# A four-layer model on 8 cores: the first layer's queries, keys and values projected for all 64 steps ahead of the recurrence, with the weight packs split and issued in another order

**Profiler page.** How to read it: one execution, slowest core, us unless ns; L and a number is a source line. 1 busy time by engine, 2 the same in 40 slices (tenths; PEclk the granted TensorE clock), 3 DMA queues, 4 the chain that set the end, 5 groups by cost and what they waited for, 6 DMA issues and landing times.

```text
span 495.9 us, 18273 instructions; the slowest of 8 cores (491.1 to 495.9 us)
## 1 busy us (share of the span) xinstructions
PE 391.8 (79%) x7780; PEld 264.3 (53%) x7780; DVE 267.1 (54%) x1057; ACT 162.1 (33%) x598; POOL 56.8 (11%) x183
## 2 busy tenths in 40 slices
PE   3477887797888888899989988886798856557897
PEld 2365455553544554566656554444687634344575
DVE  0321656647575566667765565664264456363554
ACT  2026343322434332323332233343215243262111
POOL 1550015240111010430012002000100000000000
PEclk9985999977899997869996679996579555995789
DMA  8200343333220000000000000000000000000000
GB/s 223 75 4 1 87 117 111 111 78 96 84 75 3 3 3 3 2 3 3 3 4 1 3 3 3 1 3 2 2 0 3 1 2 0 1 3 1 1 2 11
DMA packets 3825, 14.04 MB, mean 28 GB/s; under 512 B 544, under 2 KB 672, under 8 KB 3488
## 3 DMA queue, kind: packets, MB, share of 16 engines
q1 hardware_dynamic: 3744, 12.87, 9.3%
HBM read 12.73 MB, written 0.13 MB: 26 GB/s over the span
## 4 chain that ended last, share of the span: by engine, by line
PE 49%; DVE 25%; ACT 14%; issue 8%; DMA 2%; POOL 1%; POOLq 0%; SPq 0%; DVEq 0%
PE ps L828 5%; PE ps L822 5%; PE ps L839 4%; PE ps L859 4%; ACT l_p L893 4%; DVE l_uv L873 3%; DVE l_pt L882 3%; ACT l_tt L889 3%; PE ps L304 2%; DVE l_ct L875 2%; ACT l_tc L891 2%; DVE l_tt L874 2%; DVE l_nmax L880 2%; PE ps L1098 2%; DVE l_hm L878 2%
## 5 line engine op out<-in xcount | busy, mean ns | idle before, releaser
L822 PE MATMUL ps<-l_fill 128*128 128x384 bf16 x222 | 55.8, 369 | 0.8 <-ACT ln_r L186 0.4
L839 PE MATMUL ps<-l_cq,l_hm 128*4 128x64 f32 x512 | 20.2, 234 | 24.6 <-DVE l_hm L878 24.3
L893 ACT ACTIVATE l_p<-ps,l_nmax 128x65 f32<-128x65 f32 x64 | 20.4, 318 | 53.1 <-DVE l_nmax L880 52.9
L873 DVE SCALAR_TENSOR_TENSOR l_uv<-l_tt 128x64 f32<-128x64 f32 x64 | 16.3, 255 | 35.1 <-ACT l_tt L889 35.1
L896 ACT ACTIVATE l_y<-ps,l_rcp 128x32 f32<-128x32 f32 x64 | 18.5, 289 | 39.7 <-PE ps L859 38.1
L889 ACT ACTIVATE l_tt<-ps 128x96 f32<-128x96 f32 x64 | 16.1, 252 | 45.3 <-PE ps L828 45.1
L828 PE MATMUL ps<-pack_lstm,l_attn 128*4 128x128 f32 x504 | 27.6, 294 | 3.1 <-DVE l_attn L885 1.7
L822 PEld LDWEIGHTS ps<-l_fill 128*128 128x128 bf16 x222 | 19.8, 106 | 18.7 <-issue 10.7
L844 PE MATMUL ps<-pack_lstm,l_hm 128*32 128x128 f32 x512 | 29.4, 303 | 0.0
L814 PE MATMUL ps<-pack_lstm,xn 128*4 128x128 f32 x512 | 28.8, 302 | 0.3 <-DVE xn L193 0.3
L881 DVE TENSOR_TENSOR l_ch<-l_cw,ps 128x256 f32<-128x256 f32 x64 | 26.9, 421 | 3.0 <-PE ps L844 2.8
(11 more groups left out here) (393 smaller groups left out, 863.9 us busy)
## 6 DMA issues: line engine op xcount, KB each, us to landing
pack_moe<-in_moe SPq DMA_DIRECT2D x16, 433.0 KB, 3.7
pack_lstm<-in_lstm SPq DMA_DIRECT2D x1, 1634.5 KB, 15.0
pack_attn<-in_attn SPq DMA_DIRECT2D x1, 1048.5 KB, 8.5
pack_mid<-in_mid SPq DMA_DIRECT2D x2, 485.5 KB, 3.6
pack_mid<-in_mid SPq DMA_DIRECT2D x2, 485.0 KB, 3.7
pack_first<-in_first SPq DMA_DIRECT2D x1, 448.0 KB, 3.4
pack_ffn<-in_ffn SPq DMA_DIRECT2D x1, 402.5 KB, 9.1
out_x<-pack_first SPq DMA_DIRECT2D x1, 128.0 KB, 1.7
```

The lines of the kernel that those rows point to most:

```text
L822: nc.tensor.matmul(ps[:, SC, 128:128 + FILL], l_fill16[:, 0:128], l_fill16[:, 0:FILL], start=True, stop=True)
L839: mm = nc.tensor.matmul(score[32 * j:32 * j + B, 0:T], l_hm[:, cut(j, B)], l_cq[:, cut(j, T)], start=False, stop=True)
L873: nc.vector.scalar_tensor_tensor(l_uv[:, :, :], l_tt[:, 0:2, :], 1.0, l_tt[:, 2:5:2, :], ALU.add, ALU.mult).wait_op(l_tanh_ready, t + 1, G ...
L893: nc.scalar.activation(l_p[:, :], score, ACT.Exp, bias=l_nmax[:, :], accum_out=l_sum[:, :]).wait_op(l_max_ready, t + 1, GE).then_inc(l_exp ...
```

**Timings so far.**

- time, median of 3: 497.1 us
- span of the profiled execution: 495.9 us (core 5, the slowest; 491.1 to 495.9)
- mean granted TensorE clock of the cores: 0.831 to 0.855
- PE, DVE, ACT, POOL busy: 79%, 54%, 33%, 11%
- chain that ended last: PE 49%, DVE 25%, ACT 14%, issue 8%, DMA 2%
- pack DMAs: KB, us from issue to landing: first 448.0, 3.4; attn 1048.5, 8.5; ffn 402.5, 9.1; lstm 1634.5, 15.0
- ScalarE's eight copies of attended values, prologue: 2.0 us busy (256 ns each)
- L304 (projections) on the chain: 2% of the span

**Reference program.**

```python
def _L0_xattn_ref(q, k, v, Wq, bq, Wk, bk, Wv, bv, Wo, bo):
    ...
    Q = (q @ Wq.T + bq).reshape(b, h, s, d)
    K = (k @ Wk.T + bk).reshape(b, h, s, d)
    V = (v @ Wv.T + bv).reshape(b, h, s, d)
    attn = _topk_attention(Q, K, V, TOPK)
    out = attn.reshape(b, s, e)
    return out @ Wo.T + bo

def _topk_attention(Q, K, V, topk):
    scores = jnp.einsum('bhqd,bhkd->bhqk', Q, K) / jnp.sqrt(jnp.asarray(d, Q.dtype))
    topk_scores, topk_idx = jax.lax.top_k(scores, topk)
    probs = jax.nn.softmax(topk_scores, axis=-1)
    ...

def _L1_xattn_ref(x, context, W_ih, W_hh, b_ih, b_hh, Wq, Wout, b_out):
    def attend(h):
        q = h @ Wq.T
        scores = jnp.einsum('bc,bsc->bs', q, context)
        alpha = jax.nn.softmax(scores, axis=-1)
        ctx = jnp.einsum('bs,bsc->bc', alpha, context)
        return jnp.tanh(jnp.concatenate([ctx, h], axis=-1) @ Wout.T + b_out)
    def step(carry, x_t):
        h, c, attn = carry
        inp = jnp.concatenate([x_t, attn], axis=-1)
        gates = inp @ W_ih.T + b_ih + h @ W_hh.T + b_hh
        i, f, g, o = jnp.split(gates, 4, axis=-1)
        c = jax.nn.sigmoid(f) * c + jax.nn.sigmoid(i) * jnp.tanh(g)
        h = jax.nn.sigmoid(o) * jnp.tanh(c)
        out = attn_out = attend(h)
        return ((h, c, attn_out), out)
    ...

x = x + _L0_xattn_ref(_layernorm(x), ctx, ctx, ...)
x = x + _L0_ffn_ref(_layernorm(x), ...)
x = x + _L1_xattn_ref(_layernorm(x), ctx, ...)
...
```

**Modification.** K and Q, then V, are each projected once for all 64 steps: 64 matmuls of 64 columns into two PSUM banks, where there were 64 of 16, 64 of 16 and 64 of 32 columns. K is copied whole; of Q and V the part for steps 0 to 15 is copied first and the rest in a second copy. Nothing is projected in the recurrence. The attn pack is split in keys (K and Q weights) and attn (V and output weights), the lstm pack in setup and lstm. First, keys and attn are issued at once; setup after the K projection; lstm and then ffn after the first scores. The recurrence's context products (`l_pre_tensor`) move to other banks and ahead of `a1_turn_values`, VectorE takes half of the attended copies of the prologue, and GpSimd does the bias ahead of the scaling of weights.

```diff
--- before.py
+++ after.py
@@ -54,12 +54,12 @@
 
 PACKS = {
     "first": [("ident", 128, 128), ("centre", 128, 128), ("mean", 128, 128), ("x", 128, TOK), ("cT", 128, TOK)],
-    "attn": [("wq", 128, R * 32), ("wk", 128, R * 32), ("wv", 128, R * 32), ("wo", 128, 4 * 128),
-             ("bq", 128, R), ("bk", 128, R), ("bv", 128, R), ("bo", 128, 1)],
+    "keys": [("wk", 128, R * 32), ("wq", 128, R * 32), ("bk", 128, R), ("bq", 128, R)],
+    "attn": [("wv", 128, R * 32), ("wo", 128, 4 * 128), ("bv", 128, R), ("bo", 128, 1)],
     "ffn": [("u1", 128, RANK), ("v1", RANK, FF), ("u2", 128, FB * RANK), ("v2", RANK, D), ("b1", 128, FB), ("b2", 128, 1)],
-    "lstm": [("w_x", 128, 512), ("w_a", 128, 512), ("w_h", 128, 512), ("l_wq", 128, 128), ("wout_c", 128, 128),
-             ("wout_h", 128, 128), ("b_out", 128, 128), ("b_ih", 128, 512), ("b_hh", 128, 512), ("rowmask", 2, 4 * 32),
-             ("colmask", 2, T + 1), ("rowsel", 128, B)],
+    "setup": [("b_ih", 128, 512), ("b_hh", 128, 512), ("l_wq", 128, 128), ("wout_c", 128, 128), ("b_out", 128, 128),
+              ("rowmask", 2, 4 * 32), ("colmask", 2, T + 1), ("rowsel", 128, B)],
+    "lstm": [("w_x", 128, 512), ("w_a", 128, 512), ("w_h", 128, 512), ("wout_h", 128, 128)],
     "moe1": [("router1", 128, E), ("up1", 128, E * HID), ("gate1", 128, E * HID), ("down1", 128, E * HID),
              ("up1s", 128, HID), ("gate1s", 128, HID), ("down1s", 128, HID), ("rank", 128, E)],
     "mid": [("gw", 128, 3 * 2 * NH), ("gb", 128, 2 * NH), ("scale", 128, 1), ("headmean", 128, 128), ("headcentre", 128, 128),
@@ -286,64 +286,44 @@
         ROUNDS = [range(t0 // STEPS, t1 // STEPS) for t0, t1 in RANGE_0]
         A1_Q, A1_K, A1_V = 0, 1, 2
         A1_ORDER = (A1_K, A1_Q, A1_V)
-        A1_NEXT, A1_LAST = len(A1_ORDER), 2 * len(A1_ORDER)
-        A1_LAST_BANK = 6
-        A1_SC, A1_P, A1_OUT = 3, 3, 5
+        A1_BANKS = (0, 2, 0)
+        A1_COPIED = ((1, 0, T), (2, 0, T // 4), (3, T // 4, T), (4, 0, T // 4), (5, T // 4, T))
+        A1_ALL = len(A1_COPIED)
+        A1_SC, A1_P, A1_OUT = (4, 3, 3, 3), 3, 5
         A1_AV, A1_VT = (4, 7, 7, 7), (7, 6, 6, 6)
         (a1_proj_ready, a1_proj_copied, a1_scored, a1_vt_ready, a1_v_copied, a1_max_ready, a1_shifted, a1_exp_ready, a1_rcp_ready,
          a1_prob_ready, a1_turned, a1_pt_copied, a1_attended, a1_o_copied, a1_out_ready, a1_sum_ready) = [sem("a1_" + s) for s in (
              "proj_ready", "proj_copied", "scored", "vt_ready", "v_copied", "max_ready", "shifted", "exp_ready", "rcp_ready",
              "prob_ready", "turned", "pt_copied", "attended", "o_copied", "out_ready", "sum_ready")]
-        v8_zeroed, a1_rest_ready, a1_rest_copied = sem("v8_zeroed"), sem("a1_rest_ready"), sem("a1_rest_copied")
-
-        def a1_project_rows(bank, m, rows, t0, t1):
-
+        v8_zeroed = sem("v8_zeroed")
+
+        def a1_project(pe, order):
+
+            m, bank = A1_ORDER[order], A1_BANKS[order]
             src = xn if m == A1_Q else cT
-            for i, r in enumerate(rows):
+            for r in range(R):
                 for j in range(B):
-                    mm = nc.tensor.matmul(ps[32 * j:32 * j + 32, bank, cut(i, t1 - t0)], a1_w[m][:, r, :],
...
-            a1_project_rows(A1_LAST_BANK, A1_ORDER[e // 2], range(8 * (e % 2), 8 * (e % 2) + 8), *RANGE_0[2]).then_inc(a1_rest_ready, 1)
+                    mm = nc.tensor.matmul(ps[32 * j:32 * j + 32, bank + r // 8, cut(r % 8, T)], a1_w[m][:, r, :], src[:, cut(j, T)], start=True, stop=True)
+            mm.then_inc(a1_proj_ready, 1)
 
         def a1_scores(pe, h):
 
             if h == 0:
                 pe.wait_ge(a1_proj_copied, 2)
             else:
-                pe.wait_ge(a1_rest_copied, A1_NEXT if h == 1 else A1_NEXT + A1_LAST)
                 pe.wait_ge(ln_done, 3 if h == 1 else 5)
             for pr in range(2):
                 for g2 in range(2):
                     g = 4 * h + 2 * g2 + pr
                     for j in range(B):
                         part = slice(32 * j, 32 * j + 32)
-                        mm = nc.tensor.matmul(ps[64 * g2:64 * g2 + 64, A1_SC + j, cut(pr, 64)], a1_q8[part, g, :], a1_k8[part, g, :],
+                        mm = nc.tensor.matmul(ps[64 * g2:64 * g2 + 64, A1_SC[h] + j, cut(pr, 64)], a1_q8[part, g, :], a1_k8[part, g, :],
                                               start=True, stop=True)
             mm.then_inc(a1_scored, 1)
 
         def a1_turn_values(pe, h):
             if h == 0:
-                pe.wait_ge(a1_proj_copied, 3)
-            else:
-                pe.wait_ge(a1_rest_copied, A1_NEXT if h == 1 else A1_NEXT + A1_LAST)
+                pe.wait_ge(a1_proj_copied, 4)
             for g2 in range(2):
                 g = 4 * h + 2 * g2
                 mm = nc.tensor.transpose(ps[:, A1_VT[h], 128 + 128 * g2:256 + 128 * g2], a1_v8t[:, g:g + 2, :].rearrange("p a b -> p (a b)"), ident)
@@ -381,21 +361,14 @@
             if 3 in parts:
                 mm.then_inc(a1_out_ready, 1)
 
-        def a1_copy_rows(bank, m, first, n, t0, t1):
...
-            a1_copy_rows(A1_LAST_BANK, A1_ORDER[e // 2], 8 * (e % 2), 8, *RANGE_0[2]).wait_op(a1_rest_ready, A1_NEXT + e + 1, GE).then_inc(a1_rest_copied, 1)
+        def a1_copy(dve, which):
+
+            _, t0, t1 = A1_COPIED[which]
+            order = (which + 1) // 2
+            m, bank, groups = A1_ORDER[order], A1_BANKS[order], slice(t0 // 4, t1 // 4)
+            src = ps[:, bank:bank + 2, :].rearrange("p a (r g t) -> p (a r) g t", r=8, t=4)[:, :, groups, :]
+            dst = (a1_q8, a1_k8, a1_v8t)[m][:, groups, :].rearrange("p g (r t) -> p r g t", r=R)
+            nc.vector.tensor_tensor(dst, src, spread(spread(a1_b[m], 2, (t1 - t0) // 4), 3, 4), ALU.add).wait_op(a1_proj_ready, order + 1, GE).then_inc(a1_proj_copied, 1)
 
         def a1_count(h, half):
             return 1 if h == 0 else 2 * h + half
...
@@ -449,15 +422,15 @@
                 act.wait_ge(a1_attended, h)
             nc.scalar.copy(a1_pt[:, :, :].rearrange("p a b -> p (a b)"), ps[:, A1_P, :]).wait_op(a1_turned, h + 1, GE).then_inc(a1_pt_copied, 1)
 
-        def a1_copy_attended(act, h, copies):
-            act.wait_ge(a1_attended, h + 1)
+        def a1_copy_attended(engine, copy, h, copies):
+            engine.wait_ge(a1_attended, h + 1)
             for g in range(4):
                 for r in range(2):
                     if 2 * g + r not in copies:
                         continue
                     src = ps[32 * r:32 * r + 32, A1_AV[h], :].rearrange("p (n k g t) -> p n k g t", n=8, k=4, g=4)[:, :, :, g, :]
                     dst = a1_o[32 * g:32 * g + 32, :, cut(h, 64)].rearrange("p k (n q t) -> p q n k t", q=2, t=4)[:, r, :, :, :]
-                    nc.scalar.copy(dst, src).then_inc(a1_o_copied, 1)
+                    copy(dst, src).then_inc(a1_o_copied, 1)
 
         def a1_zero_gpsimd(pool):
             nc.gpsimd.memset(a1_v8[:, :, :, :], 0.0).then_inc(v8_zeroed, 1)
...
@@ -589,14 +560,14 @@
         def first_tensor(pe):
             t0, t1 = RANGE_0[0]
             a1_scores(pe, 0)
+            have(pe, "attn")
+            pe.wait_ge(a1_proj_copied, 1)
             a1_project(pe, A1_ORDER.index(A1_V))
+            pe.wait_ge(a1_shifted, 1)
+            l_pre_tensor(pe)
             a1_turn_values(pe, 0)
-            l_pre_tensor(pe)
-            a1_project_next(pe, 0)
             a1_turn_probs(pe, 0)
-            a1_project_next(pe, 1)
             a1_attend(pe, 0)
-            a1_project_next(pe, 2)
             a1_out(pe, 0, range(4))
             for which in (1, 2):
                 pe.wait_ge(x_done, done(0, which))
@@ -609,15 +580,16 @@
             n = B * (t1 - t0)
             a1_largest(dve, 0, 0)
             a1_shift(dve, 0, 0)
-            a1_copy_projected(dve, A1_ORDER.index(A1_V))
             a1_sums(dve, 0)
             a1_inverse(dve, 0)
             a1_normalise(nc.vector, 0, range(0, 4))
+            have(dve, "attn")
+            a1_copy(dve, 3)
             dve.wait_ge(v8_zeroed, 1)
             a1_values(dve, 0)
+            a1_copy(dve, 4)
             l_pre_vector(dve)
-            for e in range(A1_NEXT):
-                a1_copy_next(dve, e)
+            a1_copy_attended(dve, nc.vector.tensor_copy, 0, range(1, 8, 2))
             a1_add(dve, 0)
             ln_vector(dve, 1, n, xn_bt[:, :, t0:t1])
             yield from f2_vector(dve, EARLY, 0)
@@ -628,7 +600,7 @@
             n = B * (t1 - t0)
             a1_exps(act, 0)
             a1_copy_probs(act, 0)
-            a1_copy_attended(act, 0, range(8))
+            a1_copy_attended(act, nc.scalar.copy, 0, range(0, 8, 2))
             yield from ln_scalar(act, 0, 1, n, eps_ln)
             yield from f2_scalar(act, EARLY, 0)
             yield from ln_scalar(act, 0, 2, n, eps_ln)
@@ -696,20 +668,10 @@
                     a1_copy_probs(act, h)
                     for k, copies in enumerate((range(0, 2), range(2, 5), range(5, 8))):
                         yield u["o", h, k]
```

(71 more changed lines are left out.)

**Predicted.** The prediction took the chain through TensorE in the first 47 us, before the recurrence, as what the change acts on. Its terms, 3 + 3 + 2 - 1.5 + 1 = 7.5 us saved, led to 489.6 us, range 485.5 to 494.0 us.

**Outcome.** Change in run time: -1.6%.

The changed kernel takes 489.09 us (median of 4 runs, 488.62 to 489.67) against 497.47 us for the kernel before in the same comparison (496.35 to 498.03): a ratio of 0.984, 95% interval 0.981 to 0.988. The forecast was 489.6 us.

A forecast was written before the change was run, and what follows sets the result against it.

The forecast's parts named there:

- The stall of 4.55 us: Query projection before the recurrence: TensorE idles 4.55 us, read as instruction fetches queued behind pack transfers; 3 us counted as saved.
- Keys 3 us earlier: Start of the prologue: keys and queries no longer wait for the whole attention pack, about 3 us earlier.
- Projections: 15 to 35 ns per matmul record, 2 us saved: Prologue on TensorE: three wide projections at 2 to 4.5 us each replace six narrow ones (11.2 us); 2 us saved.
- VectorE's wide copies: Prologue: three copies of 768 or 1,024 columns take over 1 us each, partly beside TensorE; 1.5 us given back.
- Shared copies: Prologue: sharing ScalarE's eight copies (2.0 us) with VectorE saves 1 us.
- The sum: Whole prologue: 3 + 3 + 2 - 1.5 + 1 = 7.5 us saved.
- The recurrence: nothing: In the recurrence, removed projections (about 0.63 us on the chain at a few steps) give way to like-length fillers; nothing counted.
- The way to be slower: Fetches stall behind setup and late packs, 4.55 us each, wide projections cost 4.5 us or more: about 500 us; chance 0.03.

**Why the prediction was right, and where its parts were off.**

The time came out at 489.09 us where 489.6 us had been forecast, and the gain lies in the stretch that was named: ahead of the recurrence. Its cause was placed only partly right, and the closeness of the number is in part luck: two terms had the wrong sign against the kernel before, TensorE's clock was left out, and of the 8.4 us between the slowest cores of the two profiled executions only 5.7 us lie ahead of the recurrence, 2.7 us in stretches that the change leaves alone or hardly touches.

**Main cause.** Projecting all 64 steps at once halves the number of projection matmuls before the recurrence (192 in place of 384), and with them the blocks of instructions that TensorE must fetch. With the wide projections, their order and the shared copies, but the old packs, the kernel took 491.89 us and the recurrence began at 41.3 us on the mean core in place of 46.7, 5.4 of the 8.75 us that the whole change gained there. The direct proof is the reverse: the changed kernel with every projection matmul cut in two, the same columns in twice the matmuls, took 502.73 us and began the recurrence 13.6 us later, 8.0 us of it idle gaps between blocks and 5.4 us longer busy time. The trace shows fetches of 16 KB, seven before the recurrence in the kernel before and four in the changed one; to a starved TensorE they come 3.4 to 4.0 us apart, and a block of narrow matmuls runs in 1.9 us. The Trainium skill, "Runtime: NRT & Kernel Launch", section "Instruction fetch mechanics", has instructions arrive in blocks of 16 KiB, 256 instructions, and calls the cost of crossing into the next "mostly hidden". The size agrees with the packets here; the cost doesn't for small matmuls, with 6.7 us of gaps on the mean core before, and the measurement decides.

**The clock, which the forecast left out.** In the kernel before, TensorE ran at 1.2 GHz until 27.3 to 29.7 us; in the changed one the full 2.4 GHz sets in at 8.8 to 11.9 us. A wide projection takes 3.64 us at half the clock and 2.26 us at the full one. Three at half the clock would take 10.9 us, which is what the six narrow ones took, the last two of them at the full clock; so nearly all that was saved in matmul time, 2.8 us on the mean core, came with the clock. It rose while the first two wide projections ran, in each of the five kernels that have them. In the three kernels with narrow or halved matmuls, and gaps between their blocks, it rose at 22 us or later on 16 of the 24 cores; on the other 8 it rose at 9.3 to 12.1 us and fell again within 7 us. That the gaps hold the clock down is the plausible reading; no run changed the one without the other.

**The stall of 4.55 us.** The forecast read it as fetches queued behind pack transfers and credited 3 us. The total was near (gaps fell from 6.73 to 2.96 us, 3.8 us), but the reading was half of the story. Issuing all packs at the start again in the changed kernel costs 2.2 us of start (the kernel took 491.38 us), so the queueing is real. But the new packs alone, with narrow projections, left gaps of 5.09 us and brought only 1.6 us of start and 494.39 us. And the kernel before still has gaps of 0.9 to 1.6 us that end at 32 to 34 us, long after its last early pack has landed (by 17.6 us): the narrow matmuls run out of instructions without any pack in the way. The other cause of idle time, the block count, was not seen.

**Keys 3 us earlier, as half of the attention pack comes first.** The key projection starts 2.6 us earlier on the mean core (10.39 to 7.81 us). Right, slightly oversized; it then waits for nothing but the layer norm ahead of it on most cores.

**Projections: 15 to 35 ns per matmul record, 2 us saved.** On the slowest core the three took 3.5, 2.3 and 3.3 us (18 to 27 ns a record), 9.1 us in place of the 11.2 of the forecast; on the mean core 8.1 in place of 10.9 measured, 2.8 us. Right in size, but by the clock: with the wide projections and the old packs, where the clock rose later, they took 10.2 us.

**VectorE's wide copies: 1.5 us given back.** The sign was wrong. They take 1.2, 0.95 and 0.96 us but run beside TensorE's projections and transposes; none of the wide ones is a piece of the chain of the slowest core. TensorE's waits for the copies of projected values fell from 1.23 us (two waits) to 0.61 us (one) on every core.

**Shared copies: 1 us saved.** Against the changed kernel with all eight copies on ScalarE this is right: there the wait before the output projection was 0.97 us longer (2.36 against 1.39 us), too little to resolve over the whole kernel (489.56 us). Against the kernel before it is not a saving. There TensorE filled the time of these copies with projections for later steps and waited for none of them; in the changed kernel it waits 1.39 us for them and 0.68 us for the copy of the probabilities. So 2.1 us were lost where 1 us had been counted as won.

**The sum.** On the mean core: keys 2.6, gaps 3.8, projections 2.8, other matmuls of this stretch 0.8 (mostly the clock again), copies of projected values 0.6, less 2.1 for the new waits, which makes 8.5 of the 8.75 us. The forecast's terms made 7.5.

**The recurrence: nothing.** Right in sum (292.2 and 292.3 us on the mean core), but not because nothing happened. Steps 2 to 16 went from 70.4 to 71.9 us, although their projections were gone: 21 filler matmuls more took the place, and the mean granted clock of these steps was 0.85 before and 0.83 after. Later steps gave it back. The time goes with the clock and not with the number of fillers: with as many fillers and all eight copies on ScalarE these steps took 70.2 us at 0.84, and with the packs alone changed 69.3 us at 0.90. Whether more fillers bring the lower clock was not separated.

**The way to be slower** that was named, repeated stalls of 4.55 us and wide projections of 4.5 us or more, did not occur: in the changed kernel the gaps of a core sum to 3.4 us at most and no projection took over 3.64 us. Moving the setup pack still later showed how close the trade is: the gap shrank, but the context products then waited up to 5.4 us for setup, and the kernel took 491.57 us.

**What to carry to other kernels.**

When a burst of small matmuls shows idle time that ends in nothing but "issue", count the matmuls and weight loads and set the time that 128 pairs take to run against the spacing of the instruction fetches in the DMA view; if they run faster than they arrive, fewer and wider matmuls win even at the same number of columns. Bulk loads issued in the same microseconds delay those fetches, so issue early only what is used early, but check that the late packs still land before their first reader. Test the two parts apart: here the packs were worth 1.6 us alone and 3.3 us once the projections were wide. Check a granted clock of 1.00 early in a kernel against the duration of an instruction that another run has at a recorded clock, as 1.00 is also shown where nothing was recorded. And before counting a removed piece of work as won, look what waits it had filled: here 2.1 us of waits for copies came out from behind it.

**What the runs showed of the hardware that was not expected.**

- Instruction fetches of TensorE are 16 KB packets of a queue of their own. After the first stall of the kernel before, a packet starts 1.1 to 1.7 us after TensorE enters a new block (core 5: 17.75, then 18.82 us), takes 0.9 to 1.3 us, and TensorE goes on 1.3 to 1.5 us after it has ended.
- Matmuls of 32 weight columns, placed in turn at four groups of 32 output partitions, took at a granted clock of 0.50 15 to 17 ns a record with 16 columns (1.91 to 2.19 us for 128; the 1.91 by comparison, as no clock is on record there), 16 ns with 32 (4.17 us for 256) and 28 ns with 64 (3.64 us for 128): 16 columns save nothing over 32. At the full clock it was 11 ns with 16 columns (1.46 us for 128) and 18 ns with 64 (2.26 us for 128).
- By the durations of its matmuls TensorE begins this kernel at half its clock, 1.2 GHz, and when the full clock comes depends on the work: at 27.3 to 29.7 us with narrow projections and a gap of 4.0 to 4.8 us after the first of them, at 8.8 to 11.9 us with wide ones. With only the packs changed two cores had it at 10.6 and 11.8 us, lost it at 14.0 and 15.2 us among gaps of 1.3 to 2.7 us, and read 0.50 and 0.51 from 15 to 30 us. The profile shows 1.00 up to the first clock record of a core; the 16 setup matmuls of 128 columns, 0.64 us at the full clock and 1.08 us at half, give the true level.
- The eight cores, with the same program, began the recurrence between 35.99 and 41.33 us in one execution, which is why the slowest core shows 5.7 us of the gain and the mean core 8.75.
